# One tile of the first attention's values behind its first scores, and the recurrence's step row first, its steps made by GpSimd from a copy

## What was changed

In stage a the order of the value tiles becomes 2, 3, 1 and, after the second pair of scores, 0; ScalarE takes them in the same two parts. In stage c the first tile of the in-projection makes its products with the high part of the input ahead of those with the low part, after three instead of four filler products. The step row's products for tiles 0, 1, 2 come before the first for B and C, and that for tile 3 right behind it. VectorE copies the step row out of its bank once, into the last of the decay buffers, and GpSimd makes all four steps before softplus from the copy, where VectorE made two and ScalarE two. VectorE makes the input of tile 2 (before: GpSimd) and of tile 3, and the second reach comes ahead of the third softplus.

```diff
--- before.py
+++ after.py
@@ -252,6 +252,10 @@
             rwide = sb("a_rwide", [P, A_GSTEPS, A_ROWS], ctx=lay)
             rT = sb("a_rT", [P, S], ctx=lay)
             sc, tp, ob, xb = bank[0:4], bank[4:6], bank[6], bank[7]
+            VALUES = [(2, 3, 1), (0,)]
+
+            def value_bank(j):
+                return (ob, tp[1])[j // HT], j % HT
             PAIRS_A = A_STEPS // 2
             A_GPAIRS = A_GSTEPS // 2
 
@@ -340,9 +344,10 @@
 
                     def values(n):
 
-                        dst = (ob, tp[1])[n]
-                        for t in range(HT):
-                            j = n * HT + t
+                        if n:
+                            pe.wait_ge(sem("a_xb_out"), values_turn(0) + 1)
+                        for j in VALUES[n]:
+                            dst, t = value_bank(j)
                             for kt in range(KD):
                                 w = wqkv[:, :, 2, kt, :].rearrange("p g (h r) -> p g h r", r=A_ROWS)[:, :, :, 0:A_HD]
                                 ins = pe.matmul(dst[:, t * D:(t + 1) * D], xT[:, kt, j * P:(j + 1) * P], w,
@@ -412,12 +417,13 @@
                     keys(0)
                     pe.wait_ge(sem("a_w_others"), 16 * (A_GROUPS - 1))
                     values(0)
-                    values(1)
                     pe.wait_ge(sem("a_const"), 48)
                     for u in range(PAIRS_A + 3):
                         g, at = u // A_GPAIRS, u % A_GPAIRS
                         if u < PAIRS_A:
                             scores(u)
+                        if u == 1:
+                            values(1)
                         if 2 <= u < PAIRS_A + 2:
                             turn(u - 2)
                         if u == PAIRS_A + 2:
@@ -471,9 +477,10 @@
                     def take_values(n):
                         act.wait_ge(sem("a_xb_in"), values_turn(n) + 1)
                         act.wait_ge(sem("a_zeroed"), 3)
-                        for t in range(HT):
-                            ins = act.activation(val[:, n * HT + t, :, 0:A_HD],
-                                                 (ob, tp[1])[n][:, t * D:(t + 1) * D].rearrange("p (h d) -> p h d", d=A_HD),
+                        for j in VALUES[n]:
+                            src, t = value_bank(j)
+                            ins = act.activation(val[:, j, :, 0:A_HD],
+                                                 src[:, t * D:(t + 1) * D].rearrange("p (h d) -> p h d", d=A_HD),
                                                  ACT.Copy)
                         ins.then_inc(sem("a_xb_out"), 1)
 
@@ -487,7 +494,6 @@
                     act.wait_ge(sem("a_x"), 48)
                     take_queries(0)
                     take_values(0)
-                    take_values(1)
                     for u in range(PAIRS_A + 2):
                         g, at = u // A_GPAIRS, u % A_GPAIRS
                         if u >= 2:
@@ -507,6 +513,8 @@
                                     act.wait_ge(sem("a_turned"), s - 5)
                                 act.activation(pr[s % 6][:, 0:w], sc_of(u, n)[:, 0:w], ACT.Exp, bias=nmax[:, s:s + 1],
                                                scale=1.0, accum_out=ssum[:, s:s + 1]).then_inc(sem("a_exp"), 1)
+                        if u == 1:
+                            take_values(1)
                         if at == 2 and 0 < g < A_GROUPS:
                             take_sums(g - 1)
                         if at == 3 and g < A_GROUPS - 1:
@@ -1380,6 +1388,7 @@
 
             LOGS = [bank[b] for b in (6, 2, 3, 5)]
             LN_TOP = 20.79
+            raw = decays[RING - 1]
 
             def decayed(q):
                 return decays[q % RING]
@@ -1411,12 +1420,18 @@
 
                 @blk.tensor
                 def _(pe):
-                    keep_busy(pe, bank[3], 4)
+                    keep_busy(pe, bank[3], 3)
                     pe.wait_ge(sem("c_win_lo"), KD)
-                    for m in range(KI):
+                    for kt in range(KD):
+                        pe.wait_ge(sem("c_hi"), kt + 1)
+                        pe.matmul(bank[2][:, :], win_h[:, kt, 0:P], xh[:, kt, :], start=(kt == 0), stop=False)
+                        pe.matmul(bank[2][:, :], win_l[:, kt, 0:P], xh[:, kt, :], start=False, stop=False)
+                    for kt in range(KD):
+                        pe.wait_ge(sem("x_lo"), 5 + kt)
+                        ins = pe.matmul(bank[2][:, :], win_h[:, kt, 0:P], xl[:, kt, :], start=False, stop=(kt == KD - 1))
+                    ins.then_inc(sem("c_in"), 1)
+                    for m in range(1, KI):
                         for kt in range(KD):
-                            if m == 0:
-                                pe.wait_ge(sem("x_lo"), 5 + kt)
                             wh, wl = (w[:, kt, m * P:(m + 1) * P] for w in (win_h, win_l))
                             pe.matmul(bank[2 + m][:, :], wh, xh[:, kt, :], start=(kt == 0), stop=False)
                             pe.matmul(bank[2 + m][:, :], wl, xh[:, kt, :], start=False, stop=False)
@@ -1448,11 +1463,11 @@
                             ins.then_inc(sem("c_bc"), 1)
 
                     step_row(0)
+                    step_row(1)
+                    step_row(2)
                     rows_of_bc(0)
-                    step_row(1)
+                    step_row(3)
                     rows_of_bc(1)
-                    step_row(2)
-                    step_row(3)
                     rows_of_bc(2)
                     rows_of_bc(3)
                     keep_busy(pe, bb, 9)
@@ -1463,10 +1478,10 @@
                     ins.then_inc(sem("c_b_turned"), 1)
 
                     def turn_u(m):
-                        if m < KI - 1:
+                        if m < 2:
                             pe.wait_ge(sem("c_du"), m + 1)
                         else:
-                            pe.wait_ge(sem("c_du_last"), 1)
+                            pe.wait_ge(sem("c_du_last"), m - 1)
                         for j in range(NT):
                             ins = pe.transpose(TURNING[m][:, j * P:(j + 1) * P], du[:, m, j * P:(j + 1) * P], ident[:, :])
                         ins.then_inc(sem("c_u_turned"), 1)
@@ -1497,7 +1512,7 @@
 
                     pe.wait_ge(sem("c_dt"), KI)
                     pe.wait_ge(sem("c_e"), KI)
-                    pe.wait_ge(sem("c_v"), KI)
+                    pe.wait_ge(sem("c_v"), 1)
                     for n in range(NS + 2):
                         if n < NS:
                             for m in range(KI):
@@ -1602,10 +1617,6 @@
                     act.preload_act_table_set(EXP_LN)
                     act.activation(nega[:, :, :], alog[:, :, :], ACT.Exp).then_inc(sem("c_ea"), 1)
 
-                    def step(m):
-                        act.activation(dt[:, m, :], bank[7][:, :], ACT.Identity, scale=cols[:, DTW, m:m + 1],
-                                       bias=cols[:, DTB, m:m + 1]).then_inc(sem("c_v"), 1)
-
                     def exponential(m):
                         act.activation(du[:, m, :], bank[7][:, :], ACT.Exp, scale=cols[:, DTW, m:m + 1],
                                        bias=cols[:, DTB, m:m + 1]).then_inc(sem("c_e"), 1)
@@ -1615,13 +1626,9 @@
                         act.activation(LOGS[m][:, :], du[:, m, :], ACT.Ln, bias=1.0).then_inc(sem("c_l"), 1)
 
                     act.wait_ge(sem("c_gz"), 1)
-                    act.wait_ge(sem("c_step"), 1)
+                    act.wait_ge(sem("c_v"), 1)
                     for m in range(KI):
-                        if m < 2:
-                            act.wait_ge(sem("c_v"), m + 1)
                         exponential(m)
-                        if m >= 2:
-                            step(m)
                         logarithm(m)
                     act.wait_ge(sem("c_b_turned"), 1)
                     act.activation(bT[:, :, :].rearrange("p t n -> p (t n)"), bank[0][:, 0:NT * 2 * NS],
@@ -1729,21 +1736,15 @@
                     v.wait_ge(sem("c_zero"), 2 * NT)
                     own.mark(v.tensor_scalar(res[:, NT - 1, :], nrm[:, NT - 1, :], row1[:, 0:1], None, ALU.mult))
 
-                    def step(m):
-                        v.tensor_scalar(dt[:, m, :], bank[7][:, :], cols[:, DTW, m:m + 1], cols[:, DTB, m:m + 1],
-                                        ALU.mult, ALU.add).then_inc(sem("c_v"), 1)
-
                     v.wait_ge(sem("c_step"), 1)
-                    step(0)
+                    v.tensor_copy(raw[:, :], bank[7][:, :]).then_inc(sem("c_v"), 1)
                     v.wait_ge(sem("c_ea"), 1)
                     v.tensor_scalar(nega[:, :, :], nega[:, :, :], -1.0, LEAST, ALU.mult, ALU.max).then_inc(sem("c_nega"), 1)
-                    v.wait_ge(sem("c_e"), 1)
-                    step(1)
 
                     def softplus(m):
 
                         v.wait_ge(sem("c_l"), m + 1)
-                        v.wait_ge(sem("c_v"), m + 1)
+                        v.wait_ge(sem("c_v"), m + 2)
```

(17 more changed lines are left out.)

## The program it belongs to

```python
# stage a: causal attention, 16 heads of 16 (H = 256)
q, k, v = (x @ w_qkv.T).reshape(B, S, 3, heads, head_dim)...
probs = softmax(where(causal, q @ k.T * scale, min))
x = layernorm(x + (probs @ v) @ w_o.T)
# stage b, m: second attention (16 heads of 128) and 4 experts
x = layernorm(x + L0_ffn(x))
# stage c: state-space layer, D_INNER = 512, STATE = 16
xn = x * rsqrt(mean(x * x) + EPS) * norm_w
x_inner, z = split(xn @ in_proj_w.T)
xc = silu(conv4(x_inner) + conv_b)
x_ssm = xc @ x_proj_w.T                       # 16 of B, 16 of C, one step
dt = softplus(x_ssm[..., -1:] * dt_w + dt_b)
h = exp(dt * A) * h + (dt * xc) * B;  y = sum(h * C) + D_param * xc
x = layernorm(x + (y * silu(z)) @ out_proj_w.T + x)
# stage d: 8 experts, top 2
x = layernorm(x + L1_ffn(x))
```

## Baseline

| what | value |
| --- | --- |
| time, median of 3 runs | 456.59 us (455.16 to 473.21) |
| the profiled execution | 456.89 us; span of its slowest core in the view of cores 454.3 us |
| spans of the 8 cores | 450.3 to 454.3 us |
| mean granted TensorE clock | 0.987 (core 1, the slowest) to 0.998 |
| busy: TensorE, VectorE, ScalarE, GpSimd | 418.5, 293.3, 303.9, 205.8 us |
| chain that ended last: TensorE, ScalarE, VectorE, GpSimd | 9%, 5%, 4%, 2% of the span |

### Its profile

The page is one execution under the profiler, slowest core; times in us unless marked ns, Lnnn a source line. Parts: engine busy times, 40 slices in busy tenths (PEclk is TensorE's granted clock), DMA queues, the critical chain, the costliest instruction groups (busy, mean ns, idle before and its releaser), DMA issues. The chain is left out here.

```text
span 453.7 us, 7946 instructions; the slowest of 8 cores (450.3 to 454.3 us)
## 1 busy us (share of the span) xinstructions
PE 418.5 (92%) x2660; PEld 313.9 (69%) x2660; DVE 293.3 (65%) x771; ACT 303.9 (67%) x710; POOL 205.8 (45%) x193
## 2 busy tenths in 40 slices
PE   2999999889789999999999899999989799889996
PEld 1667666657568878878788788778675465655695
DVE  0465666468886685866858120557738889999433
ACT  2577787533668998898997662177535999995212
POOL 4112120036577877877787210013430799996000
PEclk9999999999999999999999999999999999999999
DMA  6800000013081020211100000050010297000000
GB/s 197 251 21 1 2 1 2 1 46 95 1 255 44 28 72 24 64 45 56 48 0 4 1 0 0 1 201 1 1 48 0 92 296 264 0 3 0 1 1 12
DMA packets 15916, 24.76 MB, mean 55 GB/s; under 512 B 4431, under 2 KB 8419, under 8 KB 15620
## 3 DMA queue, kind: packets, MB, share of 16 engines
q1 hardware_dynamic: 15876, 24.26, 17.3%
HBM read 24.11 MB, written 0.14 MB: 53 GB/s over the span
## 5 line engine op out<-in xcount | busy, mean ns | idle before, releaser
L973 DVE CUSTOM_DVE_ANT_0 psum<-psum,b_future 128x128 f32<-128x128 f32 (+1 forms) x64 | 31.9, 499 | 47.8 <-PE psum L748 46.6
L946 DVE SCALAR_TENSOR_TENSOR b_part<-psum,b_bqk,b_rope 64x512 f32<-64x512 f32 x64 | 48.0, 750 | 2.3
L1016 POOL TENSOR_TENSOR b_qk_l<-b_qk,b_qk_h 128x512 fp32r<-128x512 f32 x30 | 38.3, 1290 | 19.5 <-ACT b_qk_h L873 18.9
L890 ACT ACTIVATE b_pr<-psum,b_nmax 128x128 f32<-128x128 f32 (+1 forms) x64 | 34.0, 532 | 18.3 <-DVE b_nmax L973 18.3
L1643 ACT ACTIVATE c_decays<-c_reach,c_nega 128x512 f32<-128x512 f32 x64 | 43.7, 715 | 1.5 <-DVE c_hs L1783 0.2
L1008 POOL TENSOR_TENSOR b_qk<-b_part 128x512 f32<-128x512 f32 x32 | 41.1, 1293 | 7.6 <-DVE b_part L946 7.5
L1485 PEld LDWEIGHTS psum<-ident,c_scaled 128*128 128x128 f32 x256 | 27.4, 141 | 20.9 <-POOL c_scaled L1877 14.0
L574 DVE TENSOR_REDUCE a_nmax<-psum 128x2 f32<-128x256 f32 (+3 forms) x32 | 26.3, 823 | 22.3 <-PE psum L374 21.8
L1485 PE MATMUL psum<-ident,c_scaled 128*128 128x128 f32 x256 | 35.0, 279 | 4.9 <-POOL c_scaled L1877 2.5
L508 ACT ACTIVATE a_pr<-psum,a_nmax 128x128 f32<-128x128 f32 (+3 forms) x64 | 33.3, 527 | 4.2 <-DVE a_nmax L574 3.4
L895 ACT ACTIVATE b_pr<-b_pr,b_rsum 128x128 f32<-128x128 f32 (+1 forms) x64 | 36.0, 563 | 0.0
(11 more groups left out here) (274 smaller groups left out, 1133.9 us busy)
## 6 DMA issues: line engine op xcount, KB each, us to landing
b_wqk<-in_b_wqk SPq DMA_DIRECT2D x16, 256.0 KB, 2.9
d_up<-in_d_wup SPq DMA_DIRECT2D x8, 512.0 KB, 12.7
b_wv<-in_b_wv SPq DMA_DIRECT2D x8, 256.0 KB, 2.7
b_wo<-in_b_wo SPq DMA_DIRECT2D x1, 2048.0 KB, 11.7
d_dn<-in_d_wdn SPq DMA_DIRECT2D x8, 256.0 KB, 12.9
a_wqkv<-in_a_wqkv SPq DMA_DIRECT2D x4, 384.0 KB, 5.6
b_rope<-in_b_rope SPq DMA_DIRECT2D x1, 1024.0 KB, 7.3
m_up<-in_m_wup SPq DMA_DIRECT2D x4, 256.0 KB, 3.0
```

The lines of the kernel that those rows point to most:

```text
L890: act.activation(pr[s % (LAG + 1)][:, 0:w], sc[s % 2][:, 0:w], ACT.Exp, bias=nmax[:, s:s + 1], scale=-1.0, accum_out=ssum[:, s:s + 1]).the ...
L946: ins = v.scalar_tensor_tensor(out=t[lo:lo + half_p, 1, :], in0=xb_of(h, c)[hi:hi + half_p, :], scalar=bqk[lo:lo + half_p, c, 1, h:h + 1], ...
L973: v.tensor_tensor_reduce(out=x, in0=x, in1=future[:, S - w:S], scale=1.0, scalar=-LEAST, op0=ALU.add, op1=ALU.min, accum_out=nmax[:, s:s + ...
L1016: pool.tensor_tensor(qk_l[h % 2][c][:, :], qk[c][:, :], qk_h[h % 2][c][:, :].bitcast(F32), ALU.subtract).then_inc(sem("b_qk_lo"), 1)
```

## Timing with the edit

New time over old: 0.9943, so faster.

The changed kernel takes 454.35 us (median; before 456.63 us in the same comparison). The medians differ by 2.3 us. The ratio is 0.9943, with a 95% interval of 0.9927 to 0.9958: 2.6 us, or 0.6%, faster. Three of 20 runs of the changed kernel (464.69, 492.61 and 501.25 us), one of 20 before (473.21 us) and single runs further down fell in a slower state, in which cores show a lower granted clock; the medians hold them, while the ratios and all counts and means over runs leave them out. Forecast were 453.3 us and 3.3 us less.

The account below looks back on a forecast made before the run. In stage a the first scores wait for TensorE; in stage c the chain runs from in-projection through step row and GpSimd's scaled inputs into the recurrence. 0.9 + 2.6 = 3.5 us off 456.6 us; predicted 453.3 us, range 450.8 to 455.8.

Parts of the forecast that it names:

- The value tile: Stage a: three value tiles instead of four ahead of the first scores gain 0.9 us; the moved tile is nearly free.
- The forecast's way to a slower end: Attention: changed order draws longer clock drops at half speed, and GpSimd's steps hold back its inputs; then about 458.5 us.
- High products first: Stage c, in-projection: TensorE idles 0.57 us until the first low part is there; high products first gain about 0.5 us.
- Step row first and a plain copy: Stage c: step row ends one product, 1.0 us, earlier; plain copy replacing VectorE's 0.81 us step saves 0.1 us.
- ScalarE freed of its steps: Stage c: ScalarE loses two 0.77 us steps, 1.5 us together; by the sum the copy of B and C comes 3.1 us earlier.
- The failed step: Stage c: 2.6 us gained at the start of GpSimd's scaled inputs; the unchanged recurrence starts earlier by that, VectorE keeping up.
- Two sizes in the sum: Stage c, GpSimd: four steps of 0.69 us each, then two inputs of 1.6 us, make GpSimd the limit.

## Review

### Why the prediction was right in its time and wrong in one step

The forecast was 453.3 us (450.8 to 455.8); measured were 454.35 us against 456.63 us, ratio 0.9943 (0.9927 to 0.9958).

**The main cause** of the 2.6 us is TensorE's order in two places. In stage c, high products before low ones and the step row's products before those for B and C take 1.5 us off the stretch from the stage's first input tile to the residual sum: 89.3 us before, 87.8 us after. With that order alone, and the steps, inputs and scans of the other engines as before, the stretch was 87.8 us on all eight cores. In stage a, the value tile behind the second scores takes 0.7 us off the undisturbed stretch (77.0 to 76.3 us) and the falls of TensorE's clock off some cores; the mean of the cores went from 77.8 to 76.5 us. With the moved tile alone the ratio was 0.9943 (0.9925 to 0.9961), as with the whole change; adding TensorE's order in stage c took another 1.4 us (0.9 to 1.8) off the slowest core's span in the same comparison. The two means, 1.5 + 1.3 = 2.8 us, account for the 2.6 us of the time; the time is that of the slowest core, so how much of it each part gives is known only to some tenths.

**The value tile, forecast 0.9 us: right in mechanism.** From the sum of the queries to the first scores' weights were 16.42 - 14.64 = 1.78 us before and 16.83 - 15.91 = 0.92 us after; of these 0.86 us, 0.7 us arrive behind the attention. What was missing is the clock. Between 16 and 24 us the granted clock fell on 5 of 16 cores in two traces of the kernel before, behind a gap of 0.8 us or so on TensorE that all its cores have; on none of 40 cores in five kernels with the moved tile, and on none of 8 where four filler products stood in its place. A core with that fall alone took 78.1 us instead of 77.0. The forecast's way to a slower end, longer falls by the new order, is the opposite of what happened. The time of the kernel with filler there, ratio 0.9987 (0.9967 to 1.0006), can't be told from none, so the falls' share of the time is read from traces only. That the falls went away shows in the runs without a trace too: the mean granted clock of 0.988 or less that goes with this fall and a later one together stands on 20 of 168 cores before, and on none of 272 with the moved tile.

**High products first, forecast 0.5 us: right.** ScalarE's first tap came 338.68 - 335.32 = 3.36 us into the stage before, and 336.88 - 334.09 = 2.79 us after. **Step row first and a plain copy, forecast 1.0 and 0.1 us: right.** VectorE reads the row 1.48 us earlier, 0.57 us of it from the point above, and the copy took 0.69 us against 0.81 us for the step that it replaces.

**ScalarE freed of its steps, forecast a copy of B and C 3.1 us earlier: right (3.0 us), but worth nothing.** The failed step is the last one of this sum: that the 2.6 us counted at the start of GpSimd's scaled inputs reach the recurrence ("The recurrence itself doesn't change and starts earlier by that"), since "VectorE, freed of two steps but given one input, keeps up". Only 1.5 us reached it. GpSimd's scaled tiles began even 3.0 us earlier, but they no longer ran back to back, because VectorE did not keep up. Its second reach (a scan over a tile's steps), 0.94 us before, began under GpSimd's two inputs and took 2.76 us, ending 0.8 us after them; behind it stood the inputs of the third and fourth tile, and the last one came at 24.33 us into the stage, against 24.42 before. GpSimd waited 0.52 us for the third turned input. It waited 0.54 us for the fourth, which stood turned at 360.01 us while ScalarE, in the order of its program, still waited 0.87 us for VectorE's third reach and made the third decay. So the fourth scaled tile ended only 1.84 us earlier, and with it GpSimd's tiles for the second state. Of these 1.84 us another 0.3 to 0.4 were lost on TensorE, whose first products for that state now stood behind its own filler (30.96 us into the stage, with the tiles done at 30.51): VectorE reached its full rate 1.5 us earlier. From VectorE's last wait before that rate to the residual sum it is 56.1 us in the kernel before, in the changed one and in every variant of stage c (33.2 and 89.3 before, 31.7 and 87.8 after), so this point sets the end of the stage.

Two sizes in the sum missed as well and cancelled: GpSimd's four steps took 3.74 us and not four times 0.69, its two inputs 2.49 us and not 3.2.

**Luck.** Stage c gave 1.5 us where 2.6 were forecast, and stage a 1.3 us where 0.9 were, the surplus from clock falls that the forecast had counted as a danger only. The two misses partly cancel, so the time lies closer to the forecast than its steps do.

The Trainium skill, "SBUF — State Buffer", "Who interferes with whom", says that a VectorE instruction with two inputs in SBUF contends with a GpSimd instruction that reads SBUF. The traces agree for `tensor_tensor`: with the second reach moved behind the last input, the third input ran under GpSimd's and took 1.79 us instead of 0.8 us. The scan with both operands in SBUF behaves the same way, 2.76 us instead of 0.95 us.

**Could the loss have been had back by the scan's place?** Not by that alone. With the second reach moved behind the last input, that input came at 22.7 us, but ScalarE's second decay, ahead of the third copy in its program, waited 2.29 us for the reach, the fourth scaled tile came 0.6 us later, and the stretch was 88.0 us. TensorE's filler explains 0.3 us of it at most: without the four products behind each of the first scaled tiles that TensorE turns, the stretch was 87.4 us on the one core whose clock stayed at 1.00, and 87.4 to 87.9 us on the seven whose clock fell. Whether another order of ScalarE and VectorE together gives the missing microsecond was not tried.

### What to carry to other kernels

Ask of each engine that a change frees what the engine behind it will still wait for: here a copy came 3.0 us earlier and the end of the stage only 1.5 us, because what follows waits for the last of four tiles, not the first. When work moves to GpSimd, check which VectorE operations with both inputs in SBUF will run beside it, and price them at the time until GpSimd is done and their own time behind it. Look also at what stands ahead of a needed copy in its engine's program: here a decay that waited for a scan held it up. Work that fills a gap on TensorE can be worth more than its own length when the granted clock falls behind that gap, and filler taken out can bring such falls: without it in stage c the clock fell on seven of eight cores.

### What the runs showed of the hardware

A single gap of some 0.8 us on TensorE, ahead of work without a gap, went with a fall of the granted clock from 1.00 to between 0.57 and 0.69 over 4 us on 5 of 16 cores, and cost them about 1.1 us each (the others had the same gap and kept their clock); filling it with useful or idle products left 0 of 48 cores with a fall there. Falls elsewhere stayed: a granted clock of 0.94 to 0.96 in a longer stretch of the attention, between 32 and 100 us, goes with about 1.6 us more for stage a with and without the change (78.6 us instead of 77.0 before, 77.8 to 78.0 instead of 76.3 with the moved tile). In stage c, TensorE without filler behind its first turned tiles showed a granted clock of 0.50 over 4 us on four cores, and one core of eight kept 1.00.

GpSimd's operations took longer when they began beside one of VectorE's scans with both operands in SBUF. Before the change its first input product began 0.04 us into the first scan and took 1.98 us, the third 0.16 us into the second scan and took 1.85 us; the second, with no scan beside it, took 1.27 us. After the change both took 1.26 us, and VectorE's scan, which began 0.55 us into the first of them, was the one that waited, for both. Three of GpSimd's four steps took 0.76 us each; the fourth, begun 0.03 us into VectorE's first scan, took 1.50 us.
